# Last batch's feature sums in two rounded passes after the next stage's first tile, nine warming products, a later stack load

## What was changed

In the last batch the feature sums of stages 0 and 1 are split by VectorE in two rounded parts and multiplied in two passes, as in the other batches. Their norm products are put one tile later on TensorE, behind tile 0 of the following stage. The first sum of the following stage is then made from the two parts, by two operations in place of one. On ScalarE the squares of held-back tiles 1 and 2 are put ahead of the roots. The warming products become nine in place of seven, and `load_stack(0)` is issued after load 12 in place of load 8.

```
-        WARM = 7
+        WARM = 9
...
-                if g == 2 * RING:
+                if g == 3 * RING:
                     sp.wait_ge(const_done, 5)
                     sp.wait_ge(pooled, PARTS * 16)
                     load_stack(0)
...
+                if not with_next:
+                    token_square(b - 1, 1)
                 norm_root(b, 0)
...
-                if not with_next:
-                    token_square(b - 1, 1)
...
-                norm_root(b, 1)
                 if not with_next:
                     token_square(b - 1, 2)
+                norm_root(b, 1)
...
-                elif m == 0 and b < B - 1:
+                elif m == 0:
                     dve.wait_ge(norm_mm, b * 3 + st)
                     sum_h, sum_l = sum_parts(b, st - 1)
...
-                elif m == KT - 1 and st < 2 and b < B - 1:
+                elif m == KT - 1 and st < 2:
                     sum_h, sum_l = sum_parts(b, st)
...
-                elif m == 0:
-                    dve.wait_ge(norm_mm, b * 3 + st)
-                    last = nc.vector.scalar_tensor_tensor(sum_sq, sum_sq, EPS, squares[n % 2], ALU.mult, ALU.add)
...
-                if st < 2 and b < B - 1:
+                if st < 2:
                     sum_h, sum_l = sum_parts(b, st)
                     nc.tensor.matmul(bank[NORM_BANK][:, :], ones_r[:, :], sum_h, start=True, stop=False)
                     last = nc.tensor.matmul(bank[NORM_BANK][:, :], ones_r[:, :], sum_l, start=False, stop=True)
-                elif st < 2:
-                    last = nc.tensor.matmul(bank[NORM_BANK][:, :], ones[:, :], sum_sq, start=True, stop=True)
...
                             spread_bias(2)
+                        if b == B - 1 and 0 < st < STAGES - 1 and i == 0:
+                            norm_product(b, st - 1)
                     if b == B - 1 and st < STAGES - 1:
                         for tile_before in late_after(st):
                             stage_product(*tile_before)
-                        norm_product(b, st)
+                        if st == STAGES - 2:
+                            norm_product(b, st)
```

## What the kernel has to compute

```
h = (x @ W.T + adapter delta)                 # 4 batches of 512 tokens, 512 features
amp = sigmoid(h @ amp_w + amp_b);  ph = tanh(h @ ph_w + ph_b) * pi
h = (cos(ph) + sin(ph)) * amp
for l in 0, 1:
    ent = (h @ ent_w[l] + ent_b[l]) @ ent_pw[l] + ent_pb[l]
    h = layer_norm(h + ent, ln3_g[l], ln3_b[l])
    interf = sum over 2 paths of (h @ path_w[l] + path_b[l]) * (cos(phase) + sin(phase))
    h = layer_norm(h + interf, ln4_g[l], ln4_b[l])
out = x + h
```

## Baseline

| what | us |
|---|---|
| median of 3 runs | 419.09 (418.74 to 419.19) |
| the profiled execution's own time | 419.22 |
| its span in the trace | 417.4 |

### One profiled run, no edit

How to read it: one execution, slowest core, us unless ns; L and a number is a source line. 1 busy time by engine, 2 the same in 40 slices (tenths; PEclk the granted TensorE clock), 3 DMA queues, 4 the chain that set the end, 5 groups by cost and what they waited for, 6 DMA issues and landing times.

```text
span 417.4 us, 5183 instructions
## 1 busy us (share of the span) xinstructions
PE 408.5 (98%) x1821; PEld 335.8 (80%) x1821; DVE 301.1 (72%) x444; ACT 244.9 (59%) x405; POOL 72.8 (17%) x134
## 2 busy tenths in 40 slices
PE   8999999999999999999999999999999999999994
PEld 7888867888888887888888788888878888877883
DVE  5856769699489989695758646566847476478866
ACT  6726364557894778666836457664644876443323
POOL 4530000000000000060026040003513001730133
PEclk9999999999999999999999999999999999999998
DMA  8861387747535433000011510000140000201012
GB/s 285 279 272 42 134 285 287 270 134 234 187 100 174 174 139 102 0 0 2 0 31 53 202 52 0 0 2 31 51 152 0 2 0 5 98 0 50 2 48 103
DMA packets 13457, 41.55 MB, mean 100 GB/s; under 512 B 2790, under 2 KB 2806, under 8 KB 12280
## 3 DMA queue, kind: packets, MB, share of 16 engines
q1 hardware_dynamic: 13288, 40.97, 27.7%
q10 hardware_dynamic: 144, 0.26, 0.2%
HBM read 35.71 MB, written 5.51 MB: 99 GB/s over the span
## 4 chain that ended last, share of the span: by engine, by line
PE 86%; DMA 5%; DVE 4%; ACT 2%; issue 1%; SPq 1%; DVEq 0%
PE bank L1542 37%; PE bank L1473 21%; PE bank L1398 20%; DMA q_pool<-stage_h 3%; PE bank L1447 2%; PE bank L1477 2%; PE bank L1420 1%; SPq L438 1%; DVE work L1138 1%; DMA raw<-in_ent 1%; PE bank L1433 1%; DMA amp<-in_wc 1%; PE bank L1578 1%; PE bank L1500 1%; PE bank L1575 1%
## 5 line engine op out<-in xcount | busy, mean ns | idle before, releaser
L1542 PE MATMUL bank<-h_h,stage_h 128*128 128x512 f32 x128 | 50.2, 392 | 0.0
L1473 PE MATMUL bank<-x_h,mb_h 128*128 128x512 f32 x128 | 49.9, 390 | 0.0
L1542 PE MATMUL bank<-h_h,stage_l 128*128 128x512 f32 x128 | 49.8, 389 | 0.0
L1542 PE MATMUL bank<-h_l,stage_h 128*128 128x512 f32 x128 | 49.8, 389 | 0.0
L1473 PE MATMUL bank<-x_h,mb_l 128*128 128x512 f32 x128 | 49.8, 389 | 0.0
L1473 PE MATMUL bank<-x_l,mb_h 128*128 128x512 f32 x128 | 49.8, 389 | 0.0
L569 POOL TENSOR_TENSOR raw<-raw,fold 128x512 f32<-128x512 f32 x12 | 16.7, 1421 | 176.5 <-PE bank L1542 156.2
L610 ACT ACTIVATE h_h<-raw 128x1024 fp32r<-128x1024 f32 x15 | 15.8, 1061 | 25.3 <-DMA raw<-in_ent 17.7
L1542 PEld LDWEIGHTS bank<-h_h,stage_h 128*128 128x128 f32 x128 | 24.0, 188 | 5.2 <-issue 0.2
L1542 PEld LDWEIGHTS bank<-h_l,stage_h 128*128 128x128 f32 x128 | 24.0, 188 | 5.2 <-issue 0.2
L531 POOL TENSOR_TENSOR corr<-var,newton_a 128x2 f32<-128x2 f32 (+2 forms) x11 | 10.8, 986 | 99.4 <-DVE var L1208 98.8
(11 more groups left out here) (269 smaller groups left out, 1064.1 us busy)
## 6 DMA issues: line engine op xcount, KB each, us to landing
raw<-in_ent SPq DMA_DIRECT2D x24, 512.0 KB, 4.4
work<-in_ent SPq DMA_DIRECT2D x8, 512.0 KB, 4.2
raw<-in_path SPq DMA_DIRECT2D x6, 512.0 KB, 3.8
raw<-in_xr SPq DMA_DIRECT2D x3, 1024.0 KB, 4.9
out<-raw SPq DMA_DIRECT2D x12, 256.0 KB, 2.5
amp<-in_xt SPq DMA_DIRECT2D x2, 1024.0 KB, 5.9
path_t<-in_xt SPq DMA_DIRECT2D x2, 1024.0 KB, 5.8
fold<-in_ap SPq DMA_DIRECT2D x7, 256.0 KB, 5.2
```

Source lines behind the costliest of these rows:

```text
L1473: nc.tensor.matmul(dst, a[:, k, c], v[:, k, :], start=k == 0 and n == 0, stop=False)
L1542: last = nc.tensor.matmul(dst, a, v, start=k == 0 and p == 0, stop=k == KT - 1 and p == 2)
```

## Expected

TensorE was taken to bound the kernel, with an equally long norm-product loop through VectorE in the last batch. 419.22 + 5.05 - 0.50 - 1.7 + 2.5 = 424.57 us profiled, median 424.4, range 421.2 to 426.9.

## On the chip

Slower: a run takes 1.1% more time than it did.

The changed kernel takes 423.2 us (median of 4 executions, 421.86 to 424.83) against 418.91 (4 executions, 416.66 to 419.19) in the same comparison: a ratio of 1.0108, 95% interval 1.0081 to 1.0134. It is slower by about 1.1%, and the interval lies wholly above 1. Its profiled execution took 423.02 us, with a span of 421.2; that of before took 419.22, so this pair differs by 3.80.

A forecast was written before the change was run, and what follows sets the result against it.

The forecast's parts named there:

- two loops of equal length: Last batch: TensorE's own loop, 14.56 us plus a short wait, and the loop from norm product to norm product, 14.93.
- the forecast case itself: Whole kernel: longer chain plus a clock fall in stage 3, 424.4 us, own range 423.5 to 426.2, chance 0.52.
- the rival without a fall of the clock: Last batch: the chain is later but the clock doesn't fall, 421.9 us; chance 0.33.
- The chain: Last batch, through norm products 0, 1 and 2: norm product 2 comes 5.05 us later, bounds 4.1 and 5.5.
- Part 1: Last batch, norm product 0 one tile later: starts at 371.94 against 369.40; the cheaper product gives back 0.5 of 2.5 lost.
- Part 2: Last batch, root behind the square on ScalarE: table load exposed, costing 0.9 us; `feature_out` of tile 0 2.9 later.
- The rival built on it: Last batch's root: a drain after the table load delays it 1.4 us more, end 425.8; chance 0.05.
- Part 5: First layer, later stack load: TensorE's second stall, for load 9, goes, the first stays; -0.50 us, bounds 0 and -1.35.
- The prediction's first paragraph: What bounds the kernel before: TensorE busy 98%, its chain TensorE alone up to 369 us, leaving it from norm product 0.
- Part 6: Kernel start, two more warming products: gap closes, faster clock from 6.65, eight of twelve matmuls 0.21 us shorter: -1.7.
- Part 7: Last stage: 3.7 us of TensorE idleness drops the clock to 1.2 GHz, some twelve matmuls 0.21 longer: +2.5 us.
- The rival in which TensorE stays the bound: Last batch: TensorE still sets the time, each norm product saves 0.5 us, the kernel gets faster, 415.4; chance 0.07.

The follow-up runs named there:

- output work out: Changed kernel with three VectorE operations of batch 2's output (`finish_out`) moved from between the tiles to its idle times and behind the last sum: 421.24 us, ratio 1.0066.
- the kernel with the square first: Kernel before with nine warming products, later stack load, and in the last batch tile 3's square and sum ahead of its high and low parts: 415.78 us, ratio 0.9936.
- Put back: Changed kernel with norm products 0 and 1 of the last batch directly behind the held-back tiles again: 423.66 us, ratio 1.0116.
- as in the experiment: Kernel before with only the later stack load: 417.77 us, ratio 0.9977.
- the medians of the experiment: Kernel before with nine warming products in place of seven and nothing else: 417.09 us, ratio 0.9975.
- roots first: Changed kernel with the roots put back ahead of the held-back tiles' squares on ScalarE, norm products left late: 422.15 us, ratio 1.0085.
- norm products later alone: Kernel before with only norm products 0 and 1 of the last batch one tile later, plain fp32 product: 423.07 us, ratio 1.0100.
- the filler matmuls: Changed kernel with 7, 5 and 8 useless matmuls put in TensorE's three waits of the last batch: 421.67 us, ratio 1.0085.
- the split alone: Kernel before with only the last batch's split sums and their two passes, norm products and roots in their old places: 423.13 us, ratio 1.0103.

## Afterwards

### Why the prediction was right, point by point

The mechanism held: two loops of equal length, of which the change cuts the one that may be short and lengthens the other. That VectorE's list sets M in the changed kernel is shown by the output work taken out of it, and that TensorE's own pace is 14.5 by the kernel with the square first. The forecast for the profiled pair was +5.35, and +3.80 was measured. The median of 423.2 (424.4 forecast) is inside the range of 421.2 to 426.9, but under the 423.5 to 426.2 of the forecast case itself, and about midway between that forecast and the rival without a fall of the clock; it is the traces that tell the two apart, and not the time. The sizes, term by term:

**The chain, +5.05 forecast, +5.08 measured.** `feature_out` of tile 0 came 373.61 - 366.37 = 7.24 after held-back tile 1 (7.12 forecast); from norm product 0 to 1 there were 17.40 (17.3), and from 1 to 2 there were 14.97 (15.02). The wait for the low part of tile 3 was 1.74 (1.9), that ahead of norm product 1 was 1.09 (1.4).

**Part 1's account was partly wrong.** It laid 2.5 us of the chain to the later place and gave 0.5 back for the cheap product. Put back, the place gave nothing: 20.11 in both kernels. The sum was right because Part 2 had the root start with the table load and not with the norm product. The parts overlap: alone, the place costs 1.93 and the split 2.65; the two together cost 3.57, and the order of ScalarE 1.51 on top of that, which is the whole of 5.08.

**Part 2, the table load.** Square, load and root follow as forecast, with 1.0 us exposed (0.9). The drain after a load that the Trainium skill gives (ScalarE: Activation LUTs, What ACT_TABLE_LOAD costs), about 1.38 us, isn't there in this trace: the load ends at 369.44 + 1.28 = 370.72 and the root starts at 370.73. The rival built on it falls.

**Part 5, the stack load, -0.50 forecast, -0.69 measured.** The second stall went and the first stayed, as forecast; the waits went from 1.04 to 0.65. The whole stretch around them (lines 1460 to 1447, as in the experiment) went from 18.07 to 17.38. The prediction's first paragraph calls the chain up to 369 TensorE alone. It isn't: before's chain leaves TensorE from 33.3 to 59.2 us for the stores, load 9 and the two parts made from it, and this piece is the longest of them:

```profile
39.40 12.83 DMA q_pool<-stage_h
```

TensorE itself waited only 1.04 us in that time, which is why so little could be gained by taking the wait for the stores away from load 9.

**Part 6, the warming, -1.7 forecast, -2.0 measured.** The gap did not close. The warming ended at 4.74 and not at 5.3, and the first real matmul came at 5.36, 0.61 later (0.58 before): it waits for ScalarE's `x_h`, which in this execution came 0.37 later than before's 4.99, where the forecast had the operands in time. But all twelve matmuls, not eight, ran at 2.4 GHz, and so did the last of the warming. The forecast of a rise at 6.65 took the one profiled execution of before as a rule. In the profiles here the twelve are done between 7.86 and 8.70 with nine warming products (eight kernels), and at 8.20, 9.53, 10.25 and 10.27 with seven products (four kernels). Nine products don't make the fast clock certain by the first fold either: with the square first, which has nine, the first four of the twelve take from 4.93 to 6.80. So the gain of one pair depends on which executions were profiled, and that it came near 1.7 is partly luck; the medians of the experiment, 1.75 apart, are the better measure.

**Part 7, the clock, +2.5 forecast, +1.59 measured, the term that was mis-sized most.** I had 3.7 us of idleness ahead of norm product 2. It was 1.97, because the clock had fallen at 386 already: the eight matmuls from norm product 1 on took 3.45 us (386.48 to 389.93) where eight at the fast pace take 1.8, so TensorE lost 1.6 there and waited that much less later. In stage 3 the first four matmuls were still fast, and some eight cost 0.2 extra, not twelve. The term doesn't grow with the wait: behind idle times of about 2.0 to 3 us stage 3 takes 10.79 to 10.82 in each of the four traces in which the clock falls there (changed, roots first, norm products later alone, output work out), and 9.06 to 9.21 in the eight others. That it is the clock which costs this is shown by the filler matmuls.

**The rest.** Ahead of the last batch's norms 2.85 us were gained, 0.65 more than Parts 5 and 6 said. 0.3 of it is the warming by the end of the twelve, 0.16 more comes from there to line 1433 (19.04 in place of 19.20; before's clock was still slow at the start of that stretch), and 0.19 is the stack load.

The rival of an unchanged clock (421.9) is ruled out by the windows of the profiled execution. It isn't ruled out for each execution: the shortest of the changed kernel's four, 421.86, has a mean granted clock of 0.994 and the three others 0.991, and there is no trace of it. The rival in which TensorE stays the bound is ruled out by its three waits; it describes the kernel with the square first, which has none, and which came to 415.78 where that rival was put at 415.4. The nearness of the two is chance, since that kernel keeps the dearer fp32 products and takes its time out of VectorE's loop.

### What to carry to other kernels

Where two engines' loops are equally long, work taken off one and put on the other costs time and brings none: compare both loops with the time from one synchronising product to the next before giving either more work. A wait of two microseconds on TensorE costs more than its length if it lets the clock fall ahead of a stage that is TensorE's own (1.6 us here); cheap work in the gap can keep it. An operation moved ahead of a root or another function with a table of its own can expose a load that until then lay in a wait.

### What the runs showed of the hardware

The clock of TensorE can fall behind quite short gaps. In the changed kernel it went from 2.4 to 1.2 GHz behind waits of 1.74 and 1.09 us with three matmuls between them, and again behind 1.97 us followed by short products of one column. With the roots first, the like waits of 0.82 and 1.09 were passed at 2.4 GHz (the granted clock was 1.00 from 386 to 390), and with the split alone so was a single wait of 2.18, which is longer than either of the changed kernel's. So the length of the wait alone doesn't decide it in these traces; what else does stays open. It also differs between executions of one kernel, as the mean granted clocks above show.

The clock's column didn't show the start at 1.2 GHz. Before's window there reads 1.00, with half as many matmuls as it holds at full pace:

```profile
6.00:8.00 2.00, 2.00 (x6) 1.60 (x5) 2.00 (x4) 1.63 (x3) 0.00 (x0) 1.00 0.97 334
```

The same stretch of the kernel with the split alone holds eleven:

```profile
6.00:8.00 2.00, 2.00 (x11) 1.60 (x10) 2.00 (x5) 1.62 (x3) 0.00 (x0) 1.00 1.04 371
```

The distance between matmuls, 0.44 or 0.23, is the safer reading. Why the rise at the start comes early in one execution and late in another stays open, as does whether more than nine warming products would do more; neither was tried.
